# Layernorm phases without loops, in two halves, with three of eight chunks scaled by GpSimd

### What is the reference?

```python
def _layernorm(x, axis=-1, eps=1e-05):
    m = jnp.mean(x, axis=axis, keepdims=True)
    v = jnp.var(x, axis=axis, keepdims=True)
    return (x - m) / jnp.sqrt(v + eps)

x = L0_attn_x
xn = _layernorm(x)
x = x + _L0_attn_ref(xn, ...) + _L0_ffn_ref(xn, ...)
xn = _layernorm(x)
x = x + _L1_attn_ref(xn, ...) + _L1_ffn_ref(xn, ...)
xn = _layernorm(x)
x = x + _L2_attn_ref(xn, ...) + _L2_ffn_ref(xn, ...)
xn = _layernorm(x)
x = x + _L3_attn_ref(xn, ...) + _L3_ffn_ref(xn, ...)
```

### What was edited?

The loops of VectorE and ScalarE are written out with constant addresses. VectorE takes the statistics of tiles 0 to 15 and forms their mean and variance, takes four more tiles' statistics, inverts the first half's root, and goes on with the statistics of the second half. Meanwhile GpSimd scales chunks 0, 1 and 2 from the first half's values. VectorE then scales chunk 3, inverts the second half's root, and scales chunks 4 to 7. TensorE's transposes go through four PSUM banks in place of two, and ScalarE takes its second square root after the copy of chunk 0.

```diff
--- before.py
+++ after.py
@@ -133,17 +133,18 @@
     ph = Phase(nc, tag)
     X, XNT = G["X"], G["XNT"]
     stats = ph.sb("stats", [P, NT, 6])
-    mean = ph.sb("mean", [P, NT])
-    half = ph.sb("half", [P, NT])
-    sq = ph.sb("sq", [P, NT])
-    m2 = ph.sb("m2", [P, NT])
-    var = ph.sb("var", [P, NT])
-    sd = ph.sb("sd", [P, NT])
-    rstd = ph.sb("rstd", [P, NT])
+    mean, half, sq, m2, var, sd, rstd = (ph.sb(n, [P, NT]) for n in ("mean", "half", "sq", "m2", "var", "sd", "rstd"))
     XR = G["XR"]
-    pst = [ph.ps(f"t{i}") for i in range(2)]
+    H = NT // 2
+    BYPOOL = 3
+    NB = 4
+    pst = [ph.ps(f"t{i}") for i in range(NB)]
     stats_done, mv_done, sd_done, rstd_done = (ph.sem(n) for n in ("stats", "mv", "sd", "rstd"))
-    xn_done, tr_done, out_done = (ph.sem(n) for n in ("xn", "tr", "out"))
+    xn_pool, xn_dve, tr_done, out_done = (ph.sem(n) for n in ("xnpool", "xndve", "tr", "out"))
+
+    def scale(engine, n):
+        return engine.tensor_scalar(XR[:, n, :], X[:, n, :], mean[:, n:n + 1], rstd[:, n:n + 1], ALU.subtract, ALU.mult)
+
     with nc.Block() as block:
         if loads:
             @block.sync
@@ -152,49 +153,78 @@
 
         @block.vector
         def _(dve):
-            with dve.Fori(0, NT // CT) as c:
-                for k in range(CT):
-                    ins = dve.bn_stats(stats[:, c * CT + k, :], X[:, c * CT + k, :])
-                ins.then_inc(stats_done, 1)
-            dve.wait_ge(stats_done, NT // CT)
-            dve.tensor_tensor(mean[:, :], stats[:, :, 1], stats[:, :, 4], ALU.add)
-            dve.tensor_tensor(half[:, :], stats[:, :, 1], stats[:, :, 4], ALU.subtract)
-            dve.tensor_tensor(m2[:, :], stats[:, :, 2], stats[:, :, 5], ALU.add).then_inc(stats_done, 1)
-            dve.wait_ge(stats_done, NT // CT + 1)
-            dve.tensor_scalar(mean[:, :], mean[:, :], 0.5, None, ALU.mult)
-            dve.tensor_tensor(sq[:, :], half[:, :], half[:, :], ALU.mult)
-            dve.tensor_scalar(m2[:, :], m2[:, :], 4.0 / P, None, ALU.mult).then_inc(stats_done, 1)
-            dve.wait_ge(stats_done, NT // CT + 2)
-
-            dve.tensor_tensor(var[:, :], sq[:, :], m2[:, :], ALU.add).then_inc(mv_done, 1)
-            dve.wait_ge(sd_done, 1)
-            dve.reciprocal(rstd[:, :], sd[:, :]).then_inc(rstd_done, 1)
-            dve.wait_ge(rstd_done, 1)
-            with dve.Fori(0, B) as b:
-                for h in range(2):
-                    for k in range(CT):
-                        n = b * TT + (h * CT + k)
-                        ins = dve.tensor_scalar(XR[:, n, :], X[:, n, :], mean[:, bass.ds(n, 1)], rstd[:, bass.ds(n, 1)],
-                                                ALU.subtract, ALU.mult)
-                    ins.then_inc(xn_done, 1)
+            def statistics(tiles):
+                for n in tiles:
+                    ins = dve.bn_stats(stats[:, n, :], X[:, n, :])
+                return ins
+
+            def moments(h):
+                cut = slice(h * H, (h + 1) * H)
+                dve.wait_ge(stats_done, 3 * h + 1)
+                dve.tensor_tensor(mean[:, cut], stats[:, cut, 1], stats[:, cut, 4], ALU.add)
+                dve.tensor_tensor(half[:, cut], stats[:, cut, 1], stats[:, cut, 4], ALU.subtract)
+                dve.tensor_tensor(m2[:, cut], stats[:, cut, 2], stats[:, cut, 5], ALU.add).then_inc(stats_done, 1)
+                dve.wait_ge(stats_done, 3 * h + 2)
+                dve.tensor_scalar(mean[:, cut], mean[:, cut], 0.5, None, ALU.mult)
+                dve.tensor_tensor(sq[:, cut], half[:, cut], half[:, cut], ALU.mult)
+                dve.tensor_scalar(m2[:, cut], m2[:, cut], 4.0 / P, None, ALU.mult).then_inc(stats_done, 1)
+                dve.wait_ge(stats_done, 3 * h + 3)
+                dve.tensor_tensor(var[:, cut], sq[:, cut], m2[:, cut], ALU.add).then_inc(mv_done, 1)
+
+            def inverse(h):
+                cut = slice(h * H, (h + 1) * H)
+                dve.wait_ge(sd_done, h + 1)
+                dve.reciprocal(rstd[:, cut], sd[:, cut]).then_inc(rstd_done, 1)
+
+            statistics(range(H)).then_inc(stats_done, 1)
+            moments(0)
+            statistics(range(H, H + 4))
+            inverse(0)
+            statistics(range(H + 4, NT)).then_inc(stats_done, 1)
+            moments(1)
+            for c in range(BYPOOL, NT // CT):
+                if c == H // CT:
+                    inverse(1)
+                if c in (BYPOOL, H // CT):
+                    dve.wait_ge(rstd_done, c * CT // H + 1)
+                for n in range(c * CT, (c + 1) * CT):
+                    ins = scale(dve, n)
+                ins.then_inc(xn_dve, 1)
+
+        @block.gpsimd
+        def _(pool):
+            pool.wait_ge(rstd_done, 1)
+            for c in range(BYPOOL):
+                for n in range(c * CT, (c + 1) * CT):
+                    ins = scale(pool, n)
+                ins.then_inc(xn_pool, 1)
 
         @block.scalar
         def _(act):
-            act.wait_ge(mv_done, 1)
-            act.activation(sd[:, :], var[:, :], ACT.Sqrt, bias=G["eps"][:, 0:1], scale=0.25).then_inc(sd_done, 1)
-            with act.Fori(0, B) as b:
-                for h in range(2):
-                    act.wait_ge(tr_done, b * 2 + h + 1)
-                    act.copy(XNT[:, b, 1 + h * CH:1 + (h + 1) * CH], pst[h][:, :]).then_inc(out_done, 1)
+            def deviation(h):
+                cut = slice(h * H, (h + 1) * H)
+                act.wait_ge(mv_done, h + 1)
+                act.activation(sd[:, cut], var[:, cut], ACT.Sqrt, bias=G["eps"][:, 0:1], scale=0.25).then_inc(sd_done, 1)
+
+            deviation(0)
+            for c in range(NT // CT):
+                b, h = divmod(c, TT // CT)
+                if c == 1:
+                    deviation(1)
+                act.wait_ge(tr_done, c + 1)
+                act.copy(XNT[:, b, 1 + h * CH:1 + (h + 1) * CH], pst[c % NB][:, :]).then_inc(out_done, 1)
 
         @block.tensor
         def _(pe):
             for c in range(NT // CT):
-                pe.wait_ge(xn_done, c + 1)
-                if c >= 2:
-                    pe.wait_ge(out_done, c - 1)
+                if c < BYPOOL:
+                    pe.wait_ge(xn_pool, c + 1)
+                else:
+                    pe.wait_ge(xn_dve, c + 1 - BYPOOL)
+                if c >= NB:
+                    pe.wait_ge(out_done, c - NB + 1)
                 for k in range(CT):
-                    ins = pe.transpose(pst[c % 2][:, k * P:(k + 1) * P], XR[:, c * CT + k, :], G["ident"][:, :])
+                    ins = pe.transpose(pst[c % NB][:, k * P:(k + 1) * P], XR[:, c * CT + k, :], G["ident"][:, :])
                 ins.then_inc(tr_done, 1)
     ph.end()
```

### What does the profiler show before the change?

One profiled execution on the slowest core, in us unless ns is written; L12 is line 12 of the kernel. 1 busy time (PEld: TensorE's weight loads), 2 busy tenths in 40 slices (PEclk: granted clock), 3 DMA queues, 4 the chain that ended last, 5 costly groups with the idle time before them and its releaser, 6 DMA issues. The chain is left out here.

```text
span 2674.0 us, 49158 instructions
## 1 busy us (share of the span) xinstructions
PE 2335.6 (87%) x16668; PEld 1384.3 (52%) x16668; DVE 1675.1 (63%) x4898; ACT 1321.7 (49%) x2678; POOL 908.2 (34%) x1060
## 2 busy tenths in 40 slices
PE   4579998998999999999999659699999997689885
PEld 2346666996766666766766446322222223333332
DVE  7646664221666666655666666488888882678895
ACT  2136664443666666665666524146666665323322
POOL 1036664442556733332333314111111110034462
PEclk9679999998999999999999869779999999899998
DMA  6211113103011100000000006201111100000001
GB/s 156 103 50 31 32 32 82 33 29 127 17 32 16 32 4 2 17 2 18 2 2 2 3 11 194 86 19 32 33 35 33 45 19 3 33 0 0 0 0 32
DMA packets 77831, 93.67 MB, mean 35 GB/s; under 512 B 10066, under 2 KB 56163, under 8 KB 75923
## 3 DMA queue, kind: packets, MB, share of 16 engines
q1 hardware_dynamic: 64098, 77.23, 9.6%
q0 software_dynamic: 13488, 13.28, 2.5%
HBM read 54.55 MB, written 35.53 MB: 34 GB/s over the span
## 5 line engine op out<-in xcount | busy, mean ns | idle before, releaser
L957 ACT ACTIVATE WA<-a_E 128x1024 f32<-128x1024 f32 (+3 forms) x384 | 301.3, 815 | 162.0 <-PE a_E L896 123.5
L613 ACT COPY a1b_PT<-a1b_T 128x512 f32<-128x512 f32 (+3 forms) x288 | 153.7, 534 | 203.3 <-PE a1b_T L524 203.3
L434 POOL TENSOR_SCALAR XR<-XR,a1b_rinv 128x384 f32<-128x384 f32 (+1 forms) x192 | 161.9, 855 | 265.2 <-DVE a1b_rinv L686 264.9
L514 PE MATMUL a1b_S<-a1b_Kf,a1b_Qf 64*128 64x512 f32 (+3 forms) x1164 | 242.0, 521 | 0.0
L539 PE MATMUL a1b_O<-a1b_PT,WA 128*64 128x128 f32 x3456 | 225.8, 277 | 14.8 <-ACT WA L617 14.8
L681 DVE COPY a1b_PT<-a1b_T 128x128 f32<-128x128 f32 (+3 forms) x288 | 140.6, 488 | 154.0 <-PE a1b_T L524 153.8
L872 PE MATMUL a_S<-a_KS,a_QS 54*128 54x512 bf16 (+3 forms) x768 | 205.2, 354 | 33.1 <-DVE a_mx L993 19.3
L539 PEld LDWEIGHTS a1b_O<-a1b_PT,WA 128*64 128x64 f32 x3456 | 186.0, 137 | 81.8 <-ACT a1b_PT L613 39.7
L434 POOL TENSOR_SCALAR WA<-WA,a1b_rinv 128x128 f32<-128x128 f32 (+1 forms) x194 | 121.3, 638 | 214.7 <-DVE a1b_rinv L686 214.7
L872 PEld LDWEIGHTS a_S<-a_KS,a_QS 54*128 54x128 bf16 x768 | 60.4, 94 | 237.4 <-DVE a_mx L993 132.0
L604 ACT ACTIVATE XR<-XR,a1b_nmax 128x384 f32<-128x384 f32 (+1 forms) x192 | 168.1, 881 | 3.2
(11 more groups left out here) (430 smaller groups left out, 5098.6 us busy)
## 6 DMA issues: line engine op xcount, KB each, us to landing
WA<-in_w SPq DMA_DIRECT2D x8, 1024.0 KB, 10.1
a_QS<-qstack SPq DMA_DIRECT2D x32, 216.0 KB
a_KS<-kstack SPq DMA_DIRECT2D x32, 216.0 KB
a1b_tb<-tab SPq DMA_DIRECT2D x12, 512.0 KB, 4.6
qstack<-f_parts SPq DMA_DIRECT2D x24, 256.0 KB, 4.0
kstack<-f_parts SPq DMA_DIRECT2D x24, 256.0 KB, 4.1
f_slots<-f1r_zrows SPq DMA_DIRECT2D x9, 516.0 KB, 6.5
f1t_xs<-f_slots SPq DMA_DIRECT2D x9, 516.0 KB, 6.0
```

The source lines that it names most:

```text
L434: pool.tensor_scalar(soft(i0, u), soft(i0, u), rinv[:, n:n + 1], 1.0, ALU.mult, ALU.mult).then_inc(n_sb, 1)
L514: pe.matmul(pS[k % NB][:, 0:hi - lo], Qf[half, b0 % 2, i0 * P:(i0 + 1) * P], Kf[half, b0 % 2, lo:hi], start=True, stop=True).then_inc(s_ps, 1)
L613: act.copy(PT[:, i % 2 * HG + u, lo:hi], pT[0][:, 0:hi - lo]).then_inc(t_sb_a, 1)
L957: act.activation(PT[:, q % NP, :, off:CH], pE[q % 2][:, :, off:CH], ACT.Exp).then_inc(e_sb, 1)
```

### What were the times without the change?

| what | us |
| --- | --- |
| median of 3 runs (lowest to highest) | 2684.47 (2677.25 to 2685.04) |
| the profiled execution, its own time | 2675.91 |
| its span in the trace | 2674.0 |
| first layernorm phase: first statistics to end of last copy | 14.90 to 37.59 |
| second | 84.43 to 106.65 |
| third | 1549.52 to 1571.75 |
| fourth | 2273.77 to 2295.98 |

### What happened to the run time?

Change in run time: -0.43%.

| | before | after |
| --- | --- | --- |
| median of 13 runs (lowest to highest), us | 2678.27 (2673.1 to 2685.04) | 2667.27 (2662.07 to 2671.2) |
| ratio, 95% interval | | 0.9957 [0.9949, 0.9965] |
| span of the profiled execution, us | 2674.0 | 2662.4 |

The change gives 11.0 us. The forecast was 2666 us, but as 18.3 us less than a median of 2684.47 us from three runs, which thirteen runs put 6 us lower.

A forecast was written before the change was run, and what follows sets the result against it. VectorE was taken to bound each layernorm phase: 15.8 us plus a 1.4 us tail made some 17.2, 5.0 less than before. Three phases' 15.0 us and the first's 3.3 gave 18.3 less: 2666 us, range 2658 to 2676.

The forecast's parts named there:

- That VectorE bounds the phase: Layernorm phases: VectorE's statistics, mean and 32 scalings set the 22.2 us length, the last copy ending 1.42 us behind.
- VectorE's sum, 15.8 us: VectorE in the new phase: statistics 7.3, small operations 2.2, reciprocals 0.7, waiting about 0.4, twenty scalings 5.2 us.
- GpSimd's scaling at 0.36 us: GpSimd in a layernorm phase: twelve scalings from near 6 us end near 10.5, before VectorE's chunk 3 near 11.4.
- That both engines hold each other up when both read X: Layernorm phases: GpSimd at 1.14 us a scaling, phases over 2 us later, near 2694 us; chance of slower 0.03.
- The price of a slow GpSimd: Layernorm phases: GpSimd at 0.6 us a scaling saves about 3 us each, 2673 us; at 1.14, over 2 us lost.
- The first phase, at most 3.7 us by SyncE's issues at 33.86 us: First layernorm phase: SyncE issues loads until 33.86, last copy ended at 37.59, so at most 3.7 us gained, say 3.3.
- The total: All four layernorm phases: three give 15.0 us, the first 3.3, together 18.3 us less, about 2666 us.

### Why the prediction came out near, and what it missed

**Main cause of the measured outcome.** Two effects of opposite sign, told apart by kernels that hold only a part of the change. Writing out the loops shortens a layernorm phase from 22.2 to 17.8 us: with that alone the kernel took 2655.7 us against 2676.23 us before it, 20.5 us less. Cutting the work into halves and using four banks, with VectorE still doing all of the scaling, gave 18.2 us a phase and 2656.5 us: nothing gained, 0.4 us a phase lost. Giving three chunks to GpSimd makes 20.8 us of that, 2.6 us more a phase. So the loops give 4.4 us a phase and the rest takes 3.0 back; what is left of the change is 11.0 us, a ratio of 0.9957 [0.9949, 0.9965]. Between the two profiled executions (11.6 us apart) the four phases give 7.2 us, and their first statistics come sooner behind the phase in front, 1.6 us in sum (in the fourth phase VectorE idles 0.74 us before them for 1.05, and 0.75 with the loops alone written out); the 2.8 us left lie in phases whose code did not change and were not traced to a cause.

**That VectorE bounds the phase: right before the change, no longer after it.** In the kernel after, TensorE idles until GpSimd has scaled chunk 2, at 14.9 us of the phase, and has six chunks left to turn. They and their copies take 5.6 to 6.1 us. VectorE is done at 15.2 to 15.4 us and waits out the end.

**VectorE's sum, 15.8 us: right in all, by terms that missed.** VectorE ended 15.4 us into the phase. The statistics were put at 7.3 us, with 0.23 us from one to the next as inside a loop turn; written out they took 6.4 us, 0.20 us apart. The loops thus cost more than the gaps between their turns: the kernel without loops has no work on registers beside its statistics, where the trace of the kernel before, by the instructions of its line 157, shows VectorE's sequencer (DVEq) at it once for each, 93 ns in the median:

```profile
L157 DVEq FUSED_REGOPS  x128: 46/93/111, 14.8 to 2282.7; - x128
L157 DVE BATCH_NORM_STATS2 n_stats<-X x128: 293/294/296, 14.9 to 2282.9; - x128
```

The twenty scalings took 6.0 us (1.34 + 4.70) for the 5.2 forecast.

**GpSimd's scaling at 0.36 us: the step that failed.** It was put at the least time of another GpSimd instruction of the same size, a multiplication by one column and a constant, with which twelve would end at 10.5 us, off the path. The real one subtracts one column and multiplies by another, and took 0.81 us: twelve take 9.7 us and end at 14.9 us, and the phase took 20.8 us for the 17.2 forecast. The form explains it. From X into XR, 128 by 128, GpSimd takes 0.37 us to multiply by a column and a constant, 0.45 us with a second column, but 0.60 to 0.62 us for one subtraction and 0.79 us for the subtraction and multiplication with VectorE idle. With the cheap multiplication put in its place (the mean left in) the phase took 16.0 us and the kernel 2649.4 us, where the kernel before took 2678.8 in the same runs: the plan would have worked as forecast, and better, had the instruction cost what was assumed. The Trainium skill, GPSIMD Engine Reference, Engine selection, sends elementwise work to VectorE and calls GpSimd about 2 times slower for two inputs and roughly at line rate for one. Here, with one tensor input, GpSimd took 0.79 us for what VectorE did at one per 0.26 us, about 3 times; with a multiplication alone it took 0.37 us. The measurement decides: the operation counts, not only the inputs. Whether it is the subtraction as such, or any addition or subtraction ahead of the multiplication, stays open, as no run had an addition there.

**That both engines hold each other up when both read X, named as the way to a slower kernel: real, but small.** GpSimd's twelve scalings took 9.36 us with VectorE idle and 9.70 us beside it. VectorE's sixteen took 4.19 us alone and 4.70 us beside GpSimd, its chunk of four 1.11 and 1.34 us. The small operations on the second half's statistics took 1.4 us to the first scaling, and 0.9 us where GpSimd had no work. That is about 1.2 us of VectorE's time in a phase, and none of it sets the end of this kernel's phases, where TensorE waits for GpSimd. Of the 0.45 us by which a GpSimd scaling was missed (0.81 for 0.36), 0.03 us (0.34 us over twelve) comes from working side by side, and the rest is there without VectorE. The Trainium skill, SBUF — State Buffer, Who interferes with whom, says that a VectorE instruction in a two-port mode and a GpSimd instruction exclude each other for the whole of one. No row here shows the mode that VectorE worked in, and no run shows a VectorE instruction held up for all of a GpSimd scaling: the longest scaling took 0.60 us for 0.35 us alone, the longest of the small operations 0.40 us for 0.17.

**The price of a slow GpSimd: about right.** At 0.6 us a scaling the forecast saw 3 us saved in a phase, and at 1.14 us over 2 us lost; a straight line between the two puts about 1 us saved at 0.81 us. The last three phases gave 1.4 to 1.7 us. (The 1.14 us came from tiles of 1024 columns; the same line's tiles of 128 columns took 0.37 us.) The mechanism named there, chunks in order behind GpSimd, is what happened.

**The first phase, at most 3.7 us by SyncE's issues at 33.86 us: the cap was not reached.** The bound itself was read from the seventh copy; the eighth ended at 38.61, so 4.75 us were open. The phase gave 3.0 us at its last copy (38.61 to 35.61), since GpSimd held it longer than SyncE. Without the loops and without GpSimd the last copy ended at 32.42, but the next phase began only at 34.17, 1.75 us later, where the other phases need 0.7 and SyncE's issues ran to 33.31: there the cap shows.

**The total.** Four phases were to give 18.3 us; they gave 8.8 with their earlier starts, and the kernel 11.0. That 2666 us lies next to the measured 2667.27 us is luck. The gain was put 7.3 us too high, and the time it was taken from was 6.2 us too high: a median of 2684.47 us from three runs, where thirteen gave 2678.27. What follows the fourth layernorm phase, the same code in all, took 375.0 to 377.4 us in the profiles of the kernels tried, so single microseconds outside the layernorm phases are not evidence.

### What carries over to other kernels?

Price an instruction moved to GpSimd by a row of the same operations and operands; a row of the same size alone was wrong by a factor of two here. When a slower engine takes the first chunks of an in-order stream, every later chunk waits for its last one: it must finish before the faster engine has its first chunk ready. Try the parts of a change one by one: here the plainest, loops written out for short instructions, was worth almost twice the whole.

### What was not expected of the hardware?

- GpSimd's TENSOR_SCALAR on 128x128 float32: 0.37 us for multiply and multiply by a constant, 0.45 us with two columns (multiply and add, or multiply twice), 0.60 to 0.62 us for a subtraction of a column alone, 0.65 us for subtract and multiply with two constants, 0.79 us for subtract and multiply with two columns.
- A loop of four statistics a turn on VectorE costs 9.5 us for 32 of them, written out 6.3 us: 0.1 us an instruction. The Trainium skill, Advanced Engine Details and Errata, Control Flow Timing, gives about 108 ns for a compare-and-branch. No row here shows a branch by itself: a new turn leaves 0.51 us from one statistics to the next (0.29 busy and 0.22 idle) for the 0.20 us without a loop. Seven turns make 2.2 of the 3.2 us, and 24 steps inside turns, 0.23 us for 0.20, another 0.7.
